# Order of work on five engines: start, head turns and end of attention in an attention and mixture block

## What was changed

- The loads of x and of the identity are issued ahead of the conditioning rows. VectorE takes the moments of both halves before it normalises either; the modulation columns come after both norms.
- The shifted tokens stay in PSUM; `h_f` is gone. ScalarE splits the first keys' and queries' weights after the shift. The first head's queries are interleaved with its keys.
- The counts of dummy matmuls change: between the halves 10 to 4, after them 6 to 13, and the two at the second norm are left out.
- In turns 2 to 7 and 9 to 12 (`JOINED`) `attend_v` moves to the end of the turn, directly ahead of the next turn's transposes. ScalarE's copy of its result and the copy of the values move with it.
- At the end of attention some of VectorE's steps change places, and the gate product `gate_up(1, 0)` comes ahead of the second tile's transposes and `gate_up(1, 1)` ahead of `route(1)`.
- `c_silu` has a place of its own instead of one in the attention's region.

```diff
--- before.py
+++ after.py
@@ -53,7 +53,7 @@
     STEP_TURNS += [("gu", _g, 0), ("gu", _g, 1), ("d", _g - 1, 0)]
 STEP_TURNS.append(("d", GROUPS - 1, 0))
 LATE = H - 3
-WARM_FIRST, WARM_HALF, WARM_TURN, WARM_NORM = 14, 10, 6, (0, 2, 0)
+WARM_FIRST, WARM_HALF, WARM_TURN = 14, 4, 13
 LASTS = [(m, t) for t in LAST_TILES for m in (H - 2, H - 1)]
 OUTS = [(H - 3, 0), (H - 2, 0), (H - 3, 1), (H - 1, 0), (H - 2, 1), (H - 1, 1)]
 
@@ -91,6 +91,7 @@
         rw_sb = sb("rw_sb", [P, C, E])
         mod = sb("mod", [P, 4 * C])
         gate = sb("gate", [P, 2, M])
+        c_silu = sb("c_silu", [P, C, P])
         gsign = sb("gsign", [P, M])
         c_both = sb("c_both", [P, M + C])
         gabs = c_both[:, 0:M]
@@ -132,7 +133,6 @@
         v_lo = ab("v_lo", [P, 2, C, VG * D], F32R)
 
         xn = ab("xn", [P, TB, M])
-        h_f = ab("h_f", [P, C, T])
         h_hi = ab("h_hi", [P, C, T], F32R)
         h_lo = ab("h_lo", [P, C, T], F32R)
         rope_sb = ab("rope_sb", [P, 2, T + Q])
@@ -140,7 +140,6 @@
         meanvar = ab("meanvar", [P, TB, 2])
         rstd = ab("rstd", [P, TB])
         var_first = ab("var_first", [P, TB])
-        c_silu = ab("c_silu", [P, C, P])
         wcols_sb = ab("wcols_sb", [P, 2, 2 * C, M])
         wrows_sb = ab("wrows_sb", [P, C, 2 * M])
 
@@ -408,6 +407,8 @@
             VALUES[H - 2 * VG + turn].append(piece)
         PIECES = [(0, b, 0, VG) for b in range(TB)] + [piece for turn in VALUES for piece in turn]
 
+        JOINED = [j for j in range(2, H - 2) if len(VALUES[j]) <= 1]
+
         def value_bank(n):
 
             return BK_Y if n < 2 * TB and n % 2 else BK_V
@@ -449,9 +450,9 @@
                 sp.dma_start(raw_d[:, g % 2], wd[g]).then_inc(ld_d[g % 2], 16)
 
             sp.dma_start(xn[:, 0:2, :], x[0]).then_inc(ld_x[0], 16)
-            sp.dma_start(c_both[:, :], c_rows).then_inc(ld_c, 16)
             sp.dma_start(xn[:, 2:4, :], x[1]).then_inc(ld_x[1], 16)
             sp.dma_start(id_f[:, :], ident).then_inc(ld_id, 16)
+            sp.dma_start(c_both[:, :], c_rows).then_inc(ld_c, 16)
             for b in range(C):
                 sp.dma_start(wcols_sb[:, 0, 2 * b:2 * b + 2], wcols[b]).then_inc(ld_mod[b], 16)
             load_head(0)
@@ -535,22 +536,26 @@
                 def keys(w, h, c, first=False, last=False):
                     nc.tensor.matmul(PS[:, BK_K, :], w[:, 0, c, 0], h[:, c, :], start=first, stop=last)
 
+                def queries(w, h, c, first=False, last=False):
+                    return nc.tensor.matmul(PS[:, BK_Q, 0:Q], w[:, 0, c, 1], own(h[:, c, :]), start=first, stop=last)
+
                 pe.wait_ge(whi_qk, 1)
                 pe.wait_ge(hhi_done, 1)
                 keys(qk_hi, h_hi, 0, first=True)
+                queries(qk_hi, h_hi, 0, first=True)
+                pe.wait_ge(hhi_done, 2)
+                keys(qk_hi, h_hi, 1)
+                queries(qk_hi, h_hi, 1)
                 pe.wait_ge(hlo_done[0], 1)
                 keys(qk_hi, h_lo, 0)
-                pe.wait_ge(hhi_done, 2)
-                keys(qk_hi, h_hi, 1)
+                queries(qk_hi, h_lo, 0)
                 pe.wait_ge(wlo_qk, 1)
                 for c in range(C):
                     keys(qk_lo, h_hi, c)
+                    queries(qk_lo, h_hi, c)
                 pe.wait_ge(hlo_done[1], 1)
                 keys(qk_hi, h_lo, 1, last=True)
-                for c in range(C):
-                    last = mm3(PS[:, BK_Q, 0:Q], qk_hi[:, 0, c, 1], qk_lo[:, 0, c, 1],
-                               own(h_hi[:, c, :]), own(h_lo[:, c, :]), c == 0, c == C - 1)
-                last.then_inc(qk_done, 1)
+                queries(qk_hi, h_lo, 1, last=True).then_inc(qk_done, 1)
 
             def project_v(n):
                 g, j, h0, h1 = PIECES[n]
@@ -685,7 +690,7 @@
                 project_qk(j + 2)
                 if j > 1 and early:
                     project_v(PIECES.index(VALUES[j][0]))
-                if j > 0:
+                if j > 0 and j not in JOINED:
                     attend_v(j - 1)
                 if j < 2 or not early:
                     for piece in VALUES[j][early:]:
@@ -694,6 +699,8 @@
                     project_o(j - 2)
                     for piece in VALUES[j][1:]:
                         project_v(PIECES.index(piece))
+                if j in JOINED:
+                    attend_v(j - 1)
             turn_prob(H - 3, tiles(H - 3))
             score(H - 2, [1, 0])
             pe.wait_ge(roped, H)
@@ -720,7 +727,6 @@
             project_last(H - 2, 1)
             for c in range(C):
                 modulation_row(1, c)
-            keep_warm(WARM_NORM[0], BK_T[0])
 
             def turn_h2(t):
                 pe.wait_ge(normed2, t + 1)
@@ -792,16 +798,14 @@
             pe.wait_ge(ld_router, 16)
             turn_h2(0)
             project_last(H - 1, 1)
-            keep_warm(WARM_NORM[1], BK_Q)
             route(0)
-            keep_warm(WARM_NORM[2], BK_Q)
             gate_first(0)
             pe.wait_ge(row_kept, 1)
             gate_up(0, 1)
+            gate_up(1, 0)
             turn_h2(1)
-            gate_up(1, 0)
+            gate_up(1, 1)
             route(1)
-            gate_up(1, 1)
             gate_first(2)
             gate_up(2, 1)
             turn_hv(0)
@@ -995,14 +999,14 @@
                 return nc.scalar.activation(dst, src, ACT.Identity, bias=mod[:, o + b:o + b + 1],
                                             scale=mod[:, o + C + b:o + C + b + 1])
 
-            split_qk(0)
             act.wait_ge(cols_ready, 2)
             act.wait_ge(h_turned, 2)
-            shift_scale(h_f[:, 0], PS[:, BK_H[0], :], 0, 0).then_inc(h_act, 1)
+            shift_scale(PS[:, BK_H[0], :], PS[:, BK_H[0], :], 0, 0).then_inc(h_act, 1)
+            split_qk(0)
             act.wait_ge(h_act, 1)
-            copy(h_hi[:, 0], h_f[:, 0]).then_inc(hhi_done, 1)
+            copy(h_hi[:, 0], PS[:, BK_H[0], :]).then_inc(hhi_done, 1)
             act.wait_ge(h_dve, 1)
-            copy(h_hi[:, 1], h_f[:, 1]).then_inc(hhi_done, 1)
+            copy(h_hi[:, 1], PS[:, BK_H[1], :]).then_inc(hhi_done, 1)
             for c in range(C):
                 split_v(0, c)
             act.wait_ge(ld_rope, 16)
@@ -1042,17 +1046,22 @@
                 if j > 0:
                     for t in tiles(j):
                         scale(j, t)
-                if j > 0:
+                if j > 0 and j not in JOINED:
                     out_high(j - 1)
                 if j == H - 3:
                     split_o(H - 1)
                     last_rot_high(0)
-                for piece in VALUES[j][early:] if j > 0 else []:
-                    v_copy(PIECES.index(piece))
+                if j not in JOINED:
+                    for piece in VALUES[j][early:] if j > 0 else []:
+                        v_copy(PIECES.index(piece))
                 if j in VALUE_TURNS:
                     split_v(*VALUE_TURNS[j])
                 for turn in EXPERT_TURNS.get(j, []):
                     split_expert(*turn)
+                if j in JOINED:
+                    out_high(j - 1)
+                    for piece in VALUES[j]:
+                        v_copy(PIECES.index(piece))
             for t in tiles(H - 3):
                 pt_copy(H - 3, t)
             last_rot_high(1)
@@ -1199,22 +1208,22 @@
 
                 dve.wait_ge(cols_ready, 2 * C)
                 dve.wait_ge(h_turned, 2)
-                nc.vector.tensor_scalar(h_f[:, 1], PS[:, BK_H[1], :], mod[:, C + 1:C + 2], mod[:, 1:2],
+                nc.vector.tensor_scalar(PS[:, BK_H[1], :], PS[:, BK_H[1], :], mod[:, C + 1:C + 2], mod[:, 1:2],
                                         ALU.mult, ALU.add).then_inc(h_dve, 1)
 
             def low_tokens(c):
 
                 dve.wait_ge(hhi_done, c + 1)
-                nc.vector.tensor_tensor(h_lo[:, c], h_f[:, c], h_hi[:, c].bitcast(F32),
+                nc.vector.tensor_tensor(h_lo[:, c], PS[:, BK_H[c], :], h_hi[:, c].bitcast(F32),
                                         ALU.subtract).then_inc(hlo_done[c], 1)
 
             moments(0)
+            moments(1)
             norm(0)
-            moments(1)
+            norm(1)
             dve.wait_ge(silu_c, 1)
             dve.wait_ge(ld_mod[0], 16)
             mod_columns(0, 0)
-            norm(1)
             dve.wait_ge(ld_mod[1], 16)
             mod_columns(0, 1)
             shifted_tokens()
@@ -1337,8 +1346,8 @@
             sign_gate(row_of(0))
             size_gate(row_of(0))
             last_inverse(H - 1, 1)
+            last_low(H - 2, 0)
             bound_gate(0, row_of(0))
-            last_low(H - 2, 0)
             last_low(H - 1, 0)
 
 
@@ -1382,9 +1391,9 @@
             variance(0)
             last_low(H - 2, 1)
             gate_kept()
+            last_low(H - 1, 1)
+            norm2(0)
             add_kept()
-            norm2(0)
-            last_low(H - 1, 1)
             shift_scale2(0)
             gated(1)
             h2_low(0)
@@ -1448,8 +1457,8 @@
```

(2 more changed lines are left out.)

## What the kernel has to compute

```python
h = layernorm(x) * (1 + ca) + sa          # modulation from silu(c) @ wmod
q, k, v = h @ wq, h @ wk, h @ wv          # 16 heads of 128, model width 256
s = (rope(q) @ rope(k).T) / 128           # causal
x = x + ga * (softmax(s) @ v) @ wo
h = layernorm(x) * (1 + cb) + sb
p, sel = top_k(softmax(h @ router.T), 8)  # 32 experts, shares renormalised
x = x + gb * sum_e p_e * (silu(h @ wg_e) * (h @ wu_e)) @ wd_e   # inner width 96
```

## Where the time went without the edit

| what | before |
|---|---|
| median of 3 runs | 194.44 us |
| the profiled execution: its time, its span | 194.4 us, 192.6 us |
| TensorE matmul busy | 185.0 us (96%) |
| VectorE, ScalarE, GpSimd busy | 71%, 70%, 69% |
| GpSimd, tenths busy in slices 11 to 18 of 40 (48.2 to 86.7 us) | 9 7 8 9 9 9 9 9 |
| TensorE's longest waits after the start, as the waits view gives them | 0.5 us for `x1n`, 0.2 us each for `ao_lo` (L1262 and L1267) and `qk_lo` |
| chain that ended last, largest shares | TensorE 61%, GpSimd 13%, VectorE 9% |

### Its profile

How to read it: one execution, slowest core, us unless ns; L and a number is a source line. 1 busy time by engine, 2 the same in 40 slices (tenths; PEclk the granted TensorE clock), 3 DMA queues, 4 the chain that set the end, 5 groups by cost and what they waited for, 6 DMA issues and landing times.

```text
span 192.6 us, 3746 instructions; the slowest of 8 cores (191.9 to 192.6 us)
## 1 busy us (share of the span) xinstructions
PE 185.0 (96%) x1240; PEld 166.1 (86%) x1240; DVE 137.5 (71%) x311; ACT 135.4 (70%) x302; POOL 132.2 (69%) x92
## 2 busy tenths in 40 slices
PE   7779999999999999999999999999999999999993
PEld 2348878899998898798999999898899999999993
DVE  2599998886877786686867688768795383553963
ACT  4066868998798999687798878955876476664420
POOL 0424279899978999996976994631199869787300
PEclk9999999999999999999999999999999999999999
DMA  7999950998203004204910020000006634620001
GB/s 148 260 324 331 320 195 0 235 306 306 83 0 109 3 0 121 104 0 133 255 52 0 0 87 0 0 0 3 0 2 248 232 130 131 247 78 7 0 0 54
DMA packets 6914, 21.70 MB, mean 113 GB/s; under 512 B 880, under 2 KB 1392, under 8 KB 6896
## 3 DMA queue, kind: packets, MB, share of 16 engines
q1 hardware_dynamic: 6896, 21.47, 35.5%
HBM read 21.20 MB, written 0.26 MB: 111 GB/s over the span
## 4 chain that ended last, share of the span: by engine, by line
PE 61%; POOL 13%; DVE 9%; issue 8%; ACT 5%; DMA 3%; SPq 0%; ACTq 0%; DVEq 0%; POOLq 0%
PE PS L497 17%; PE PS L499 16%; PE PS L498 16%; POOL rot_lo L1508 5%; PE PS L625 4%; POOL rot_f L1535 3%; DMA xn<-x 3%; PE PS L611 3%; POOL v_lo L1508 2%; POOL gu_lo L1508 2%; ACT rot_hi L884 2%; ACT prob L969 1%; DVE PS L1248 1%; DVE sinx L1240 1%; DVE sinx L1241 1%
## 5 line engine op out<-in xcount | busy, mean ns | idle before, releaser
L1508 POOL TENSOR_TENSOR rot_lo<-rot_f,rot_hi 128x768 fp32r<-128x768 f32 (+1 forms) x15 | 26.6, 1773 | 11.7 <-ACT rot_hi L884 11.7
L1508 POOL TENSOR_TENSOR gu_lo<-raw_gu,gu_hi 128x768 fp32r<-128x768 f32 x16 | 29.9, 1873 | 6.7 <-ACT gu_hi L884 3.5
L1248 DVE CUSTOM_DVE_ANT_0 PS<-PS,mask 128x512 f32<-128x512 f32 (+1 forms) x32 | 17.5, 576 | 12.1 <-PE PS L499 11.8
L1535 POOL TENSOR_TENSOR rot_f<-cosx,sinx 128x768 f32<-128x768 f32 x14 | 25.9, 1848 | 0.3 <-DVE sinx L1241 0.3
L969 ACT ACTIVATE prob<-PS,negmax 128x256 f32<-128x256 f32 (+1 forms) x31 | 17.7, 575 | 10.4 <-DVE negmax L1248 10.3
L1508 POOL TENSOR_TENSOR qk_lo<-raw_qk,qk_hi 128x512 fp32r<-128x512 f32 x16 | 20.8, 1301 | 5.3 <-ACT qk_hi L884 5.3
L1237 DVE TENSOR_TENSOR cosx<-PS,rope_sb 128x768 f32<-128x768 f32 x16 | 15.3, 957 | 8.7 <-PE PS L499 8.7
L497 PE MATMUL PS<-h_hi,qk_hi 128*128 128x256 f32 (+1 forms) x62 | 21.1, 340 | 0.2 <-POOL qk_lo L1508 0.2
L499 PE MATMUL PS<-h_hi,qk_lo 128*128 128x256 f32 (+1 forms) x62 | 20.8, 335 | 0.0
L498 PE MATMUL PS<-h_lo,qk_hi 128*128 128x256 f32 (+1 forms) x62 | 20.8, 335 | 0.0
L497 PE MATMUL PS<-h_hi,gu_hi 128*128 128x256 f32 x72 | 20.8, 288 | 0.0
(11 more groups left out here) (184 smaller groups left out, 579.5 us busy)
## 6 DMA issues: line engine op xcount, KB each, us to landing
raw_gu<-wgu SPq DMA_DIRECT2D x8, 768.0 KB, 6.6
raw_qk<-wqk SPq DMA_DIRECT2D x7, 512.0 KB, 4.9
raw_d<-wd SPq DMA_DIRECT2D x8, 384.0 KB, 4.3
raw_v<-wv SPq DMA_DIRECT2D x4, 512.0 KB, 8.2
raw_o<-wo SPq DMA_DIRECT2D x4, 512.0 KB, 8.7
xn<-x SPq DMA_DIRECT2D x2, 256.0 KB, 4.1
wcols_sb<-wcols SPq DMA_DIRECT2D x2, 256.0 KB, 5.5
raw_qk<-wfirst SPq DMA_DIRECT2D x2, 256.0 KB, 7.2
```

The costliest lines, as they stand in the source:

```text
L1248: nc.vector.tensor_tensor_reduce(s, s, mask[:, T - KEYS[t]:T], -1.0, 3e38, ALU.add, ALU.min, negmax[:, m % 2, t:t + 1]).then_inc(maxed, 1)
L1508: return nc.gpsimd.tensor_tensor(dst, src, hi.bitcast(F32), ALU.subtract)
L1535: nc.gpsimd.tensor_tensor(rot_f[:, :], cosx[:, :], sinx[:, :], ALU.add).then_inc(rotated, 1)
```

## On the chip

New time over old: 0.989, so faster.

| | before | after |
|---|---|---|
| ratio of the times, after to before | | 0.989, 95% interval 0.986 to 0.993 |
| median time of the runs with no lowered clock | 194.5 us | 192.4 us |
| profiled execution: time, span | 194.4 us, 192.6 us | 193.4 us, 191.6 us |
| spans of its eight cores: lowest, median, highest | 191.9, 192.25, 192.6 us | 189.1, 189.8, 191.6 us |
| TensorE matmul busy | 185.0 us | 184.6 us |

The change saves about 2.1 us, 1.1% (0.7 to 1.4%). Some executions, five of ten of the kernel before and one of eleven of the changed one, ran with a lowered TensorE clock on one die and took 210 to 214 us; they are left out throughout, and where a kernel of the experiments has no others, only its start is compared.

What follows compares the result with a forecast made beforehand. The prediction took TensorE, 96% busy, to bound the kernel nearly everywhere. Its terms, -0.4 - 0.6 - 0.2 - 0.5 + 0.1 = -1.6 us, led from 194.4 to 192.8 us, range 191.6 to 194.4.

Steps and rivals of the forecast that it cites:

- the heads: Ten joined heads: joining values matmuls to the transposes saves 0.12 us a head, about five heads counted, -0.6 us.
- the end: End of attention and second norm: projection's wait -0.2 us, gate product before second tile's transposes -0.5, first tile's norm later +0.1.
- the start: From the loads of x through the first head's keys and queries: net about -0.4 us.
- the load of the second half: At the kernel's start: x's second half, landing at 7.08, loads one issue earlier, about 0.4 us.
- idle time filled by queries: First head: queries interleaved with keys also fill idle time; no size of its own given.
- The slow product: VectorE's 1.49 us modulation product at the start should be freed by moving ScalarE's key/query split behind the shift.
- Two counter-terms: At the start, against the gain: ScalarE's split sits ahead of the first high part; 13 dummy matmuls may run slightly long.
- the strongest way to the other side: Joined heads: ScalarE still at its splits, TensorE waits some 0.3 us in each of ten, about 196 us; slower by over 2%: 0.03.

## Afterwards

### Why the prediction was too small: right at the heads and the end, wrong at the start

The measured gain is the sum of three parts, and the start is the largest of them. With the changes of the start alone the last matmul ended 1.1 us earlier and the ratio to the kernel before was 0.994. With the ten joined heads alone, TensorE saved 0.73 us between the first values matmul and its end (ratio 0.994), and with the changes at the end alone 0.65 us (0.996). In the median core, over all executions, the three saved 1.0, 0.8 and 0.7 us, and the whole change 2.4 us. So the parts add up, and the ratios of the start and of the heads are too close to be told apart. The prediction had 1.6 us in all, 192.8 us; measured were 2.1 us, 192.4 us, inside its range. That the total came nearer than the start's term is in part because the heads and the end were sized well, and in part luck: the metric got 2.1 us, 0.3 us less than the median core.

**The start: the step that failed.** It was priced at a net 0.4 us: the load of the second half one issue earlier, with "all that follows" hanging on it, a slow modulation product freed and idle time filled by queries, against ScalarE's split now ahead of the first high part and too many dummy matmuls. It brought 1.1 us (first values from 14.96 to 13.86 us; with three executions of the old start averaged, 14.82 us, it is 1.0 us). The prediction read the wait of the slowest core, where VectorE did stand 0.57 us for the load. On six of the eight cores it didn't wait for the load at all, but for its own program. Core 2 before:

```profile
6.16 0.73 DVE L1173 TENSOR_SCALAR xn<-xn,meanvar,rstd 128x256 f32<-128x256 f32 x2 [1.09 <-POOL rstd L1553]
6.81 0.75 DVE L1185 BATCH_NORM_STATS2 stats<-xn 128x6 f32<-128x256 f32 x2
...
9.09 0.74 DVE L1173 TENSOR_SCALAR xn<-xn,meanvar,rstd 128x256 f32<-128x256 f32 x2 [0.58 <-POOL rstd L1553]
```

VectorE stood 1.09 us, on every core, until GpSimd had the first half's `rstd`, before it measured the second half, and it put two modulation products ahead of the second norm. With the early load but VectorE's old order (and the old counts of dummies) in the changed kernel, the first key came at 12.30 us, as before (12.28 us), against 11.61 us in the changed kernel; with VectorE's new order but the old order of loads, at 12.15 us. So the early load, with the split against it, brought the first key nothing by itself, and load and order together about 0.7 us of the 1.1. A further 0.35 us lies between the first key and the first values, 2.62 to 2.27 us: 0.1 us by the interleaved queries, as measured by taking them apart, and the rest, as argued from waits of 0.2 to 0.6 us for `h_lo` before but not run by itself, by the order of high and low parts.

**The slow product: freed, as the prediction said, but no term of the median core.** The 1.49 us product stood on core 1. Core 3 had one of 1.48 us, and the other six cores took at most 0.43 us for each of their products. Both slow ones started 0.2 us after GpSimd's first subtraction of the weights had begun; on the other cores the products had started before it:

```profile
9.83 1.39 POOL L1508 TENSOR_TENSOR qk_lo<-raw_qk,qk_hi 128x512 fp32r<-128x512 f32 x1 [0.85 <-ACT qk_hi L884]
...
10.01 1.48 DVE L1195 CUSTOM_DVE_ANT_0 sinx<-c_both,wcols_sb 128x256 f32<-128x256 f32 x1
```

From the first key to the first values these two cores took 3.05 and 3.04 us, the others 2.59 to 2.62 us. In three executions with the old start it met three cores of 24, and in two of them the slowest, which sets the time; in five executions of kernels with the split behind the shift none of 40 cores took over 0.43 us. How often it met the slowest core in the executions without a profile isn't known.

**Two counter-terms were real.** ScalarE's split does stand ahead of `h_hi` (9.91 us, then 10.43 us on core 2). And 13 dummy matmuls ran too long on some cores: on core 4 `h_lo` began at 10.62 us, so its `h_hi` was there by then, but the first key started at 10.96 us.

**The joined heads: right in size and, for the most part, in reason.** The prediction gave each join 0.12 us and counted five of ten, as GpSimd bounds the stretch from 53 to 87 us. Around a joined head of the changed kernel, core 2 (timeline of TensorE):

```profile
102.76 0.28 PE L500 MATMUL PS<-o_hi,ao_lo 128*128 128x256 f32 x1
102.88 1.31 PE L630 MATMUL PS<-probT,vals 128*128 128x256 f32 x8
104.03 0.82 PE L616 MATMUL PS<-id_f,prob 128*128 128x128 f32 x6
```

The step into the eight matmuls is 0.12 us, against 0.16 us before (90.25 to 90.41 us); they take 1.15 us from start to the next start, against 1.19 us (90.41 to 91.60 us); and no float32r matmul stands right behind them, so the slow first one (0.36 instead of 0.28 us) is gone as well. Turns 3, 4, 5, 7, 9, 10 and 11 are each shorter by 0.13 to 0.16 us (turn 3: 6.38 against 6.54 us) and turn 2 by 0.06 us; a turn runs from one head's transposes to the next's. Turn 12 became 0.05 us longer and turn 6 0.17 us, and so did turn 8, which isn't joined, by 0.14 us (medians of the cores).

Turns 6 to 8 are one matter, and it is GpSimd's. From the low part of turn 6 on (`rot_lo`) it works with no idle time that the timeline shows. On core 2 that stretch begins at 59.82 us after the change and 60.71 us before, and its last piece is the `rot_lo` for which TensorE waits in turn 8, in the changed kernel:

```profile
59.82 1.85 POOL L1517 TENSOR_TENSOR rot_lo<-rot_f,rot_hi 128x768 fp32r<-128x768 f32 x1 [0.37 <-ACT rot_hi L888]
...
76.03 1.83 POOL L1517 TENSOR_TENSOR rot_lo<-rot_f,rot_hi 128x768 fp32r<-128x768 f32 x1
...
77.92 0.50 PE L498 MATMUL PS<-rot_hi 128*128 128x512 f32 x1 [0.29 <-POOL rot_lo L1517]
```

and before:

```profile
60.71 1.85 POOL L1508 TENSOR_TENSOR rot_lo<-rot_f,rot_hi 128x768 fp32r<-128x768 f32 x1 [0.48 <-ACT rot_hi L884]
...
76.90 1.84 POOL L1508 TENSOR_TENSOR rot_lo<-rot_f,rot_hi 128x768 fp32r<-128x768 f32 x1
...
78.80 0.50 PE L497 MATMUL PS<-rot_hi 128*128 128x512 f32 x1 [0.15 <-POOL rot_lo L1508]
```

From the first of these starts to the second it is 16.2 us in both kernels and in those with one part of the change alone, on every core; with the last piece it is 18.0 us. So nothing that TensorE saves in turns 6 and 7 comes out behind turn 8. With the joins alone the stretch began 0.3 us sooner after first values, turn 9 began 0.3 us sooner too, and turns 9 to 12 brought the rest of the 0.73 us. The prediction was right to count about half the joins. It took the stretch too long: in the slices from 53.0 to 62.6 us GpSimd is busy 7 and 8 tenths, and turns 4 and 5, up to 62 us, each got shorter by 0.15 us.

In turn 6 something else can be seen as well:

```profile
62.26 0.83 ACT L888 ACTIVATE gu_hi<-raw_gu 128x768 fp32r<-128x768 f32 x1
62.36 0.83 PE L616 MATMUL PS<-id_f,prob 128*128 128x128 f32 x6
...
62.99 0.36 ACT L888 ACTIVATE ao_hi<-PS 128x256 fp32r<-128x256 f32 x1
...
63.39 0.42 DVE L1276 TENSOR_TENSOR ao_lo<-PS,ao_hi 128x256 fp32r<-128x256 f32 x1 [0.76 <-ACT ao_hi L888]
63.49 0.40 PE L500 MATMUL PS<-rot_hi,rot_lo 128*128 128x512 f32 x1
...
63.96 0.36 PE L498 MATMUL PS<-rot_hi 128*128 128x256 f32 x1
```

TensorE went on from the attended head at 62.36 us, but ScalarE was at its splits until 62.99 us, so the low part ended at 63.81 us and the score tile that overwrites its bank came at 63.96 us. In the undisturbed turn 11 the same step was 0.24 us (98.75 to 98.99 us), here it was 0.47 us. This is the mechanism the prediction named as the strongest way to the other side, at 0.3 us in each of ten heads. Turn 6 lost 0.3 us against an undisturbed join, but inside GpSimd's stretch, where it isn't shown to have cost anything. Turn 12 lost 0.2 us so, behind the split `d_hi`, and there it counts. It did not strike in all ten.

**The end: right.** Forecast were 0.2 + 0.5 - 0.1 = 0.6 us, measured 0.65 us. With the end alone the first transposes of the second norm came 0.3 us sooner after first values; the rest is the wait of 0.46 us that TensorE had on all eight cores ahead of the second tile's transposes, which a gate product now fills. Core 2 after, with no wait:

```profile
134.83 0.34 PE L500 MATMUL PS<-gu_hi,h_lo 128*128 128x384 f32 x1
135.00 0.38 PE L735 MATMUL PS<-id_f,x1n 128*128 128x128 f32 x2
```

**What the whole gave back.** A start earlier by 1 us runs into loads that didn't become earlier. The waits view of the slowest core, core 7 of the changed kernel, from 11 to 28 us (engine, line, waited for: us in total, times, longest):

```profile
ACT v_hi L888 <- DMA raw_v<-wv: 2.2, 1, 2.2
...
PE PS L576 <- ACT v_hi L888: 0.8, 1, 0.8
```

That stands ahead of the first values: core 7 took 3.27 us from the first key to them, the others 2.23 to 2.31 us. And core 4 of the changed kernel with its queries put back behind its keys:

```profile
ACT rope_sb L1014 <- DMA rope_sb<-rope: 2.8, 1, 2.8
...
PE PS L498 <- ACT vals L889: 0.7, 1, 0.7
```

From first values to the first transposes every core of the kernel before took 13.95 to 13.98 us. In the changed kernel four cores took 14.2 to 14.6 us, and core 7 took 14.5 us besides its late start; with VectorE's old order all eight were at 13.96 to 14.02 us again. So some of the start's gain is lost on whichever core gets its loads last, and the time is that of the slowest core. How much an earlier load of the rope table or of the values' weights would return wasn't tried.

The Trainium skill, page "DMA: Bandwidth & Descriptors", section "Queues, rings and completion order", says that on each DMA engine descriptors are consumed in the order of their ring. The traces fit that: `c_rows` landed 2.7 us after its issue when it was second (core 1 before) and 6.1 us when it was fourth (core 7 after), and ScalarE started on it at 3.87 to 4.36 us on the eight cores before and at 5.97 to 8.25 us after.

### What to carry to other kernels

An engine that runs its program in order shows no wait where work for it lies ready behind a waiting instruction: list what each engine could have done in the gap, not only what released it. When two things sit on one path, as a load and the order of the work that uses it, undo each in turn; here each alone took back about the whole. Where all cores must finish, look at every core's start before taking a row of the slowest one as a term: the wait for a load and the slow product of the slowest core were not those of the others. Where one engine works without a gap for 18 us, what another engine saves inside that stretch doesn't come out at its end; count such savings only outside it.

### What the hardware showed

- Eight float32 matmuls with float32r matmuls on both sides cost 0.13 to 0.16 us more than with float32 transposes behind them: the step into them was 0.16 instead of 0.12 us, they took 1.19 instead of 1.15 us, and the first float32r matmul after them 0.36 instead of 0.28 us.
- On core 1 before, a VectorE product of two SBUF operands took 1.49 us, started at 10.18 us, beside a GpSimd subtraction that ran from 9.98 to 11.38 us; the next one took 0.42 us. On core 3 one that started at 10.01 us, beside a subtraction from 9.83 to 11.22 us, took 1.48 us. The Trainium skill, page "SBUF — State Buffer", section "SBUF: two separate sides", says that a VectorE instruction with two SBUF inputs and a GpSimd instruction that reads SBUF share a pair of ports under an exclusive lock: the one that starts first has it for its whole length. The trace agrees: each product ended 0.3 us behind its subtraction, and products that started ahead of the subtraction took 0.40 to 0.43 us.
- The first loads land at very different times from core to core: in one execution of the changed kernel with its queries behind its keys, ScalarE waited 0.2 us for the rope table on core 7 and 2.8 us on core 4.
